# A gated cross-layer with a mixture of experts: its first stage reordered, unit by unit

## The chip, the core and the metric

The kernel runs on one core of a Trainium2 chip. A core has five engines that run side by side, each through its own list of instructions, in order: TensorE (PE, with its weight loads as PEld), VectorE (DVE), ScalarE (ACT), GpSimd (POOL) and SyncE (SP), which issues transfers. They meet in semaphores: an instruction waits until a counter has reached a value. The metric is the device time of one execution in microseconds (us).

## What is computed

There are 4 batches of 512 tokens with 512 features. A first layer takes the normalised tokens through two int8-like linears with smoothing (rounded values, float arithmetic); a second takes the result, normalised again, through one shared and 16 routed experts, of which each token uses four.

```python
def _smooth_quant_linear(x, w):
    amax_x = jnp.max(jnp.abs(x), axis=0)
    amax_w = jnp.max(jnp.abs(w), axis=0)
    s = jnp.sqrt(jnp.maximum(amax_x, EPS) / jnp.maximum(amax_w, EPS))
    xs, ws = x / s, w * s
    x_scale = jnp.maximum(jnp.max(jnp.abs(xs), axis=-1, keepdims=True), EPS) / QMAX
    w_scale = jnp.maximum(jnp.max(jnp.abs(ws), axis=-1, keepdims=True), EPS) / QMAX
    x_q = jnp.clip(jnp.round(xs / x_scale), -QMAX, QMAX)
    w_q = jnp.clip(jnp.round(ws / w_scale), -QMAX, QMAX)
    return x_q @ w_q.T * x_scale * w_scale.T

def _expert_forward(xe, guw, dw):                # one batch with its own weights
    gate, up = jnp.split(_smooth_quant_linear(xe, guw), 2, axis=-1)
    return _smooth_quant_linear(jax.nn.silu(gate) * up, dw)
...
x = x + jnp.tanh(g_xattn[0]) * _L0_xattn_ref(_layernorm(x), fside_BxS2xS2_0, ctx_1024)
x = x + jnp.tanh(g_ffn[0]) * _L0_ffn_ref(_layernorm(x), ...)   # shared expert + top 4 of 16
```

## The kernel before

A batch is four row tiles of 128 tokens. The program has two stages. The first one goes through the 4 batches: linear 1 (`L=1`, 512 features in, gate and up of 256 each out), linear 2 (`L=2`, 256 in, 512 out), the residual, the second normalisation, the router, the row number of every token for each of its experts, the scatter of the normalised rows into a buffer in memory, and the shared expert on 16 row tiles (`t`). The second stage, the routed one, takes 79 tiles of scattered rows through the expert that each belongs to, while GpSimd refills the experts' weights, and gathers the results.

A linear goes so on the engines. TensorE transposes weights and x column chunk by column chunk (`w_columns`, `x_columns`) into two PSUM banks (0 and 1 for linear 1, 2 and 3 for linear 2); VectorE takes the maximum of each (`column_max`) and from them the ratio, whose root ScalarE takes (`smooth_root`); TensorE spreads the smoothing vector over the partitions (`smoothing`); ScalarE copies it to `s_row` (`copy_s`), with which GpSimd multiplies the weights in place (`smoothed_weights`); VectorE multiplies x by the inverse and takes row maxima and scales of both (`smooth_and_scale`, lines 1160 to 1170). ScalarE scales and rounds (`over_scale`), TensorE transposes, ScalarE copies to bf16 (`quantised_copy`): first the four tiles of the weights, then the four of x. Then the products (`quantised_mm`). For linear 1 ScalarE reads them out with the scale of x (`first_out`), GpSimd multiplies by the scale of the weights in two halves and, after the SiLU on ScalarE (`silu_gate`), joins gate and up (`hidden_rows`, lines 489 and 494). That gives `xa2`, the gated activations a, the x of linear 2. For linear 2 VectorE reads out (`second_out`), GpSimd adds the residual (`residual`).

`xa1` and `wa1` (x and weights of linear 1), `xa2`, `wa2` and `hid` exist once. SyncE loads the next x when the statistics of the batch before are done, and the next weights when the transposes of the four weight tiles of the batch before are done (`wq_t1`, `wq_t2`).

The order is a loop over seven steps, the same for all engines. In step `i`, linear 1 of batch `i` and linear 2 of batch `i - 1` run side by side with normalisation, router and the first two shared tiles of batch `i - 2`; the last two shared tiles of a batch come a step later. What stands where in a step is written out by hand for each engine:

```python
            for i in range(STEPS):
                first, second, shared, late = parts(i)
                ...
                if second:
                    second_out(i - 1)
                if shared and i <= B:
                    choose(b)
                ...
                elif shared:
                    place_rows(b)
```

On a shared tile, `c1` are TensorE's products with the two hidden matrices (each value split into a high and a low part, so 24 products), `a1`, `sh_product` SiLU and product, `c2`, `a2`, `sh_low` transpose and split, `c3` the 9 output products, `sh_add` the sum. `fill` is what GpSimd does for the weights of one expert: transfers for the high halves, three subtractions for the low ones, and the loads of the next expert. ScalarE also issues nine transfers that clear the result buffer (`clear_results`).

Of the kernel before, what the change touches and what calls it, by code (L numbers as in the profile page):

```python
# [41 lines left out]
def flamingo_moe(nc, x, w_gate_up, w_down, g_xattn, g_ffn, gate_w, gate_b, w1_shared, w2_shared,  # L42
# [28 lines left out]
    with ExitStack() as ctx:  # L71
# [104 lines left out]
        for L, k in LINEARS.items():  # L176
# [67 lines left out]
            "logits_by_expert logits_copied logits "  # L244
            "tanh_ready taken_ready prefix rows_ready scattered dve_chain pool_chain "
# [5 lines left out]
        s = {n: sem("s_" + n) for n in names}  # L251
        tile_in = [sem(f"s_tile_in{i}") for i in range(2)]
# [17 lines left out]
        STEPS = B + 3  # L270

        def parts(i):

            return i < B, 1 <= i <= B, 2 <= i <= B + 1, i >= 3

# [4 lines left out]
        def _(sp):  # L282
# [5 lines left out]
            def load_batch(b):  # L288
                xb = x_rows[bass.ds(b, 1)].rearrange("a p r d -> (a p) r d")
                sp.dma_start(acc[:, bass.ds(b * ROWS * D, ROWS * D)].rearrange(  # L290
                    "p (r d) -> p r d", r=ROWS), xb).then_inc(s["x_loaded"], 16)
# [11 lines left out]
            sp.wait_ge(s["consts"], 1)  # L303
            load_down(0)
            with sp.Fori(1, B, 1) as b:
                sp.wait_ge(s["ln_var1"], b)
                load_batch(b)
                sp.wait_ge(s["wq_t1"], ROWS * b)
                load_weights(b)
                sp.wait_ge(s["wq_t2"], ROWS * b)  # L310
                load_down(b)


# [48 lines left out]
        def _(pool):  # L362
# [109 lines left out]
            load_hidden(0, w1_shared)  # L472
            load_hidden(1, w3_shared)
            load_out(w2_shared)

            def smoothed_weights(b, L):

                k = wide[L]
                pool.wait_ge(s[f"s_copied{L}"], b + 1)
                g.tensor_tensor(wa[L][:, :, :], wa[L][:, :, :],  # L480
                                s_row[L][:, :].unsqueeze(1).to_broadcast([P, ROWS, k]),
                                ALU.mult).then_inc(s[f"ws_ready{L}"], 1)

            def hidden_rows(b):

                pool.wait_ge(s["wsc_e1"], b + 1)
                pool.wait_ge(s["mm_e1"], ROWS * b + ROWS)
                for at, ready in ((0, "gate_half"), (I, "up_half")):
                    g.tensor_tensor(hid[:, :, at:at + I], hid[:, :, at:at + I],  # L489
                                    wscale1[:, at:at + I].unsqueeze(1).to_broadcast([P, ROWS, I]),  # L490
                                    ALU.mult).then_inc(s[ready], 1)
                pool.wait_ge(s["up_half"], b + 1)
                pool.wait_ge(s["silu_gate"], b + 1)
                g.tensor_tensor(xa2[:, :, :], hid[:, :, 0:I], hid[:, :, I:2 * I],
                                ALU.mult).then_inc(s["a_ready"], 1)

            def residual(b):

                for r in range(ROWS):
                    pool.wait_ge(s["mm_e2"], ROWS * b + r + 1)  # L500
                    t = b * ROWS + r
                    g.tensor_tensor(acc_tile(t), out2[r], acc_tile(t),
                                    ALU.add).then_inc(s["x1_done"], 1)

            def scatter(b, these):
                pool.wait_ge(s["rows_ready"], b + 1)
                for j in these:
                    g.indirect_dma_start(  # L508
# [984 lines left out]
```

## Time and profile before

| | |
|---|---|
| median of 3 runs | 990.17 us (986.36 to 993.12) |
| the profiled execution | 990.58 us, its span 989.0 us |
| granted TensorE clock, mean | 0.908 of full speed |
| PE busy over the span | 817.7 us (83%) |
| PEld | 694.2 us (70%) |
| DVE | 425.3 us (43%) |
| ACT | 297.1 us (30%) |
| POOL | 493.6 us (50%) |

The profile is one execution as the hardware profiler saw it. Busy times are of instructions, without waits; a matmul's end is modelled, so a busy PE is not PE at its peak. A row of a timeline gives start, length, engine, line, operation, `out<-in` with partitions x elements, the number of instructions merged into it, and in brackets the idle time ahead of it with what ended it.

### The profile page before, as it was taken

What the parts mean: (1) busy time and instruction counts of PE and PEld (TensorE: products, weight loads), DVE (VectorE), ACT (ScalarE), POOL (GpSimd) and SP (SyncE); (2) the same over time, 40 slices, a digit from 0 to 9 for tenths busy, and PEclk for the clock granted to TensorE, in tenths of its full rate; (3) what the DMA queues carried; (4) which work ended last, traced back from release to release, by engine and by line L of the source; (5) the groups of instructions that cost most, each with busy time, mean ns of one, the idle gap of its engine ahead of it and who ended that gap; (6) DMA issues with size and microseconds to landing.
All of it is one profiled execution on the core that took longest, in us unless ns stands there. A gap on an engine that the chain in (4) does not pass through costs nothing.

```text
span 989.0 us, 16683 instructions
## 1 busy us (share of the span) xinstructions
PE 817.7 (83%) x4484; PEld 694.2 (70%) x4485; DVE 425.3 (43%) x864; ACT 297.1 (30%) x577; POOL 493.6 (50%) x357
## 2 busy tenths in 40 slices
PE   3647658786685787999999999999789999969992
PEld 3334536664573666988988888989679988768881
DVE  5576673674444456333333333333223333323331
ACT  1527246245323211222222223222122222212220
POOL 2853217323817645205066555065681168688772
PEclk9668767986987999999999999999889999989997
DMA  6683725806214425537279887497884588959999
GB/s 238 205 302 117 277 64 182 321 21 251 103 32 146 176 110 185 169 91 239 69 245 268 251 248 249 122 273 238 247 273 153 144 248 237 253 128 210 219 175 261
DMA packets 89258, 191.43 MB, mean 194 GB/s; under 512 B 7536, under 2 KB 26992, under 8 KB 89232
## 3 DMA queue, kind: packets, MB, share of 16 engines
q0 software_dynamic: 44800, 108.74, 40.3%
q1 hardware_dynamic: 33920, 61.13, 18.7%
q10 hardware_dynamic: 10512, 21.23, 5.8%
q8 instruction: 14, 0.23, 0.1%
q14 instruction: 12, 0.10, 0.0%
HBM read 85.43 MB, written 67.76 MB: 155 GB/s over the span
## 4 chain that ended last, share of the span: by engine, by line
PE 60%; POOL 11%; DVE 10%; ACT 7%; issue 7%; ACTq 2%; DMA 0%; DVEq 0%; POOLq 0%; SPq 0%
PE bank L594 33%; PE bank L611 14%; PE bank L602 3%; POOL acc L564 2%; PE bank L831 2%; POOL dispatched L508 2%; PE bank L698 2%; PE bank L716 2%; POOL ring_lo L431 2%; ACTq L1057 1%; DVE xr_lo L1419 1%; PE bank L739 1%; POOL hid L489 1%; POOL wa L480 1%; ACT xr_hi L887 1%
## 5 line engine op out<-in xcount | busy, mean ns | idle before, releaser
L594 PE MATMUL bank<-ring_hi,xr_hi 128*128 x632 | 170.1, 351 | 31.9 <-DVE xr_lo L1419 31.6
L594 PE MATMUL bank<-ring_lo,xr_hi 128*128 x632 | 155.5, 328 | 0.0
L594 PE MATMUL bank<-ring_hi,xr_lo 128*128 x632 | 155.4, 327 | 0.0
L594 PEld LDWEIGHTS bank<-ring_hi,xr_hi 128*128 128x128 f32 x632 | 107.0, 192 | 57.4 <-issue 57.3
L431 POOL TENSOR_TENSOR ring_lo<-raw,ring_hi 128x1408 fp32r<-128x1408 f32 x34 | 109.2, 3211 | 59.5 <-DMA ring_hi<-raw 59.2
L887 ACT ACTIVATE ht_hi<-bank 128x384 fp32r<-128x384 f32 x95 | 46.7, 492 | 270.0 <-PE bank L602 270.0
L611 PE MATMUL bank<-ring_hi,ht_hi 112*128 (+3 forms) x285 | 121.7, 427 | 5.8 <-DVE acc L1212 4.5
L1428 DVE TENSOR_TENSOR ht_lo<-bank,ht_hi 128x384 fp32r<-128x384 f32 x79 | 44.0, 557 | 177.6 <-ACT ht_hi L887 177.6
L611 PE MATMUL bank<-ring_lo,ht_hi 112*128 (+3 forms) x285 | 113.3, 398 | 0.0
L594 PEld LDWEIGHTS bank<-ring_hi,xr_lo 128*128 128x128 f32 x632 | 113.0, 191 | 0.0
L594 PEld LDWEIGHTS bank<-ring_lo,xr_hi 128*128 128x128 f32 x632 | 113.0, 191 | 0.0
L564 POOL DMA_INDIRECT acc<-expert_out,out_row x64 | 99.2, 1550 | 27.5 <-issue 23.4
L611 PE MATMUL bank<-ring_hi,ht_lo 112*128 (+3 forms) x285 | 112.9, 396 | 0.0
L446 POOL DMA_DIRECT2D ring_hi<-raw x34 | 26.6, 804 | 169.5 <-PE bank L594 158.3
L1433 DVE TENSOR_TENSOR h<-h,bank 128x352 f32<-128x352 f32 x79 | 41.2, 521 | 100.1 <-ACT h L887 100.1
L1419 DVE TENSOR_TENSOR xr_lo<-bank,xr_hi 128x512 fp32r<-128x512 f32 x79 | 54.6, 691 | 66.4 <-ACT xr_hi L887 66.4
L508 POOL DMA_INDIRECT dispatched<-xn,row_u x48 | 47.6, 991 | 58.0 <-DVE row_u L1286 44.4
L1444 DVE TENSOR_SCALAR y_out<-bank,tile_weight 128x512 f32<-128x512 f32 x79 | 59.2, 750 | 34.0 <-PE bank L611 32.8
L480 POOL TENSOR_TENSOR wa<-wa,s_row 128x2048 f32<-128x2048 f32 (+1 forms) x8 | 27.6, 3461 | 91.4 <-ACT s_row L887 91.4
L887 ACT ACTIVATE h<-bank 128x352 f32<-128x352 f32 x79 | 36.7, 465 | 112.4 <-PE bank L594 112.4
L887 ACT ACTIVATE xr_hi<-bank 128x512 fp32r<-128x512 f32 x79 | 47.3, 599 | 65.4 <-PE bank L831 31.9
L611 PEld LDWEIGHTS bank<-ring_hi,ht_hi 112*128 112x128 f32 (+1 forms) x285 | 54.3, 190 | 16.7 <-issue 7.5
(183 smaller groups left out, 1329.5 us busy)
## 6 DMA issues: line engine op xcount, KB each, us to landing
ring_hi<-raw POOLq DMA_DIRECT2D x34, 704.0 KB, 6.0
raw<-in_L_ffn_w_routed_dram POOLq DMA_DIRECT2D x32, 704.0 KB, 6.1
x_in<-dispatched SPq DMA_DIRECT2D x79, 264.0 KB, 4.0
expert_out<-zero_rows ACTq DMA_DIRECT2D x9, 2304.0 KB, 13.5
expert_out<-y_out SPq DMA_DIRECT2D x79, 256.0 KB, 4.3
ring_hi<-raw POOLq DMA_DIRECT2D x17, 768.0 KB, 4.5
raw<-in_L_ffn_w_routed_dram POOLq DMA_DIRECT2D x16, 448.0 KB, 4.6
dispatched<-zero_rows SPq DMA_DIRECT2D x1, 4224.0 KB, 15.9
```

The lines of the kernel that those rows point to most:

```text
L431: g.tensor_tensor(lo, raw13[:, :, m, :], hi.bitcast(F32), ALU.subtract).then_inc(s[("ready1", "ready3")[m]], 1)
L480: g.tensor_tensor(wa[L][:, :, :], wa[L][:, :, :], s_row[L][:, :].unsqueeze(1).to_broadcast([P, ROWS, k]), ALU.mult).then_inc(s[f"ws_ready{ ...
L508: g.indirect_dma_start(out=dispatched, out_offset=bass.IndirectOffsetOnAxis(ap=row_u[:, j:j + 1], axis=0), in_=xn2_of(b)[:, j // TOPK, :], ...
L564: g.indirect_dma_start(out=acc_tile(t), out_offset=None, in_=expert_out, in_offset=bass.IndirectOffsetOnAxis(ap=out_row[:, j:j + 1], axis= ...
L594: last = mm(outs[m], half[:, c * P:(c + 1) * P], ring13(w, slot_at, c, m), start=(c == 0 and half is x_hi and w is ring13_hi), stop=(c == ...
L602: last = transpose(into[0:size, c * P:(c + 1) * P], act[:, at:at + size], ident[:, :])
L611: last = mm(into[:, :], half[0:size, c * P:(c + 1) * P], ring2(w, slot_at, c), start=(n == 0), stop=(n == 8))
L887: return nc.scalar.activation(out, in_, ACT.Copy)
L1419: v.tensor_tensor(xr_lo[k][:, :], bank[2 + k][:, :], xr_hi[k][:, :].bitcast(F32), ALU.subtract).then_inc(s["xr_lo_s"], 1)
L1428: v.tensor_tensor(ht_lo[1 - k][:, :], bank[6][:, 0:len(HC) * P], ht_hi[1 - k][:, :].bitcast(F32), ALU.subtract).then_inc(s["d_lo"], 1)
L1433: v.tensor_tensor(h1[k][:, :], h1[k][:, :], [bank[5], bank[1]][k][:, 0:H], ALU.mult).then_inc(s["d_prod"], 1)
L1444: v.tensor_scalar(y_out[1 - k][:, :], bank[7][:, :], tile_weight[:, bass.ds(t - 1, 1)], None, ALU.mult).then_inc(s["d_y_e"], 1)
```

## The change

The first stage is written as units of one row tile or one column chunk, and the loop over steps is replaced by one list of units for each engine, written out over all batches. Beside the order these things change:

- x is quantised before the weights, and the scales of x and of the weights are taken apart (`x_scales`, `w_scales`), the latter in two halves for linear 1.
- The product of linear 1 is read out by VectorE with both scales in one instruction (`first_out`); SiLU runs by row tile, and VectorE joins gate and up (`gated`). GpSimd's `hidden_rows` is gone.
- GpSimd multiplies the weights by `s_row` in four pieces (linear 1) or two (linear 2).
- SyncE issues the loads of x of all batches at the start. The wait for `consts` stands later, ahead of the zero rows of the dispatch buffer.
- The loads of the shared expert's weights stand behind the first smoothed weights on GpSimd, and the fill of the first routed expert behind the scatters of batch 2.
- The logits are transposed into bank 4 instead of bank 6.

Cut to its core:

```diff
             load_batch(0)
             load_weights(0)
-            sp.wait_ge(s["consts"], 1)
+            load_batch(1)
             load_down(0)
-            with sp.Fori(1, B, 1) as b:
-                sp.wait_ge(s["ln_var1"], b)
-                load_batch(b)
+            load_batch(2)
+            load_batch(3)
+            for b in range(1, B):
                 sp.wait_ge(s["wq_t1"], ROWS * b)
                 load_weights(b)
                 sp.wait_ge(s["wq_t2"], ROWS * b)
                 load_down(b)
...
-            def hidden_rows(b):
...
+            for r in range(4):
+                smoothed_weights(0, 1, r)
+            fill_shared()
+            for r in range(2):
+                smoothed_weights(0, 2, r)
...
+            def x_scales(b, L):
+
+                k = wide[L]
+                dve.wait_ge(s[f"bc_i{L}"], b + 1)
+                link(v.tensor_tensor(xa[L][:, :, :], xa[L][:, :, :],
+                                     bank[2 * L - 1][:, 0:k].unsqueeze(1).to_broadcast(
+                                         [P, ROWS, k]), ALU.mult))
+                link(v.tensor_reduce(small[L]["row_max"][:, 0, :], xa[L][:, :, :], AX.X, ALU.max,
+                                     apply_absolute_value=True))
+                row_scales(b, "x", L)
...
+            def first_out(b, r):
+                if r == 0:
+                    dve.wait_ge(s["wsc_e1"], b + 1)
+                dve.wait_ge(s["mm1"], ROWS * b + r + 1)
+                v.scalar_tensor_tensor(hid[:, r, :], bank[1 - r % 2][:, :],
+                                       small[1]["q_scale"][:, 0, r:r + 1], wscale1[:, :],
+                                       ALU.mult, ALU.mult).then_inc(s["mm_e1"], 1)
+
+            def gated(b, r):
+                dve.wait_ge(s["silu_gate"], ROWS * b + r + 1)
+                if b and r == 0:
+                    dve.wait_ge(s["x1_done"], ROWS * b)
+                v.tensor_tensor(xa2[:, r, :], hid[:, r, 0:I], hid[:, r, I:2 * I],
+                                ALU.mult).then_inc(s["a_ready"], 1)
```

The lists place the units so. On GpSimd, behind the shared fill of batch 0 (`xa_106` is `xa2`, `wa_100` is `wa1`, `wa_105` is `wa2`, `lin_out` and `xa_106` also hold the output of linear 2), there was:

```order
L462 TENSOR_TENSOR ring_lo<-raw_70,ring_hi 128x1536
L413 DMA raw_70<-in_L_ffn_w_routed_dram 112x2x512
L415 DMA raw_70<-in_L_ffn_w_routed_dram 128x512
L489 TENSOR_TENSOR hid<-hid,wscale_99 128x4x256 x2
L494 TENSOR_TENSOR xa_106<-hid 128x1024
L480 TENSOR_TENSOR wa_105<-wa_105,s_row_111 128x1024
L480 TENSOR_TENSOR wa_100<-wa_100,s_row_101 128x2048
L502 TENSOR_TENSOR acc<-lin_out,acc 128x512 x2
```

And there is now:

```order
L455 TENSOR_TENSOR ring_lo<-raw_70,ring_hi 128x1536
L406 DMA raw_70<-in_L_ffn_w_routed_dram 112x2x512
L408 DMA raw_70<-in_L_ffn_w_routed_dram 128x512
L471 TENSOR_TENSOR wa_105<-wa_105,s_row_111 128x512 x2
L471 TENSOR_TENSOR wa_100<-wa_100,s_row_101 128x512 x4
L477 TENSOR_TENSOR acc<-lin_out,acc 128x512 x2
```

The three products on the hidden rows are gone, and the two products on the weights have become six pieces.

On ScalarE, in linear 1 of batch 0 (`q_inv_123` holds the inverse scales), the weights came first:

```order
L887 ACTIVATE s_row_101<-bank 128x512
L919 ACTIVATE wa_100<-wa_100,q_inv_123 128x512 x2
L928 ACTIVATE wq_t_104<-bank 128x4x128
L919 ACTIVATE wa_100<-wa_100,q_inv_123 128x512
L928 ACTIVATE wq_t_104<-bank 128x4x128
L919 ACTIVATE wa_100<-wa_100,q_inv_123 128x512
L928 ACTIVATE wq_t_104<-bank 128x4x128
L919 ACTIVATE xa_98<-xa_98,q_inv_123 128x512
```

Now all four tiles of x (`xa_98`) come ahead of them:

```order
L1078 ACTIVATE s_row_101<-bank 128x512
L1093 ACTIVATE std_116<-mean_var_115,eps_ln 128x4
L1113 ACTIVATE xa_98<-xa_98,q_inv_123 128x512 x4
L1122 ACTIVATE xq_t_103<-bank 128x4x128
L1113 ACTIVATE wa_100<-wa_100,q_inv_123 128x512
L1122 ACTIVATE xq_t_103<-bank 128x4x128
```

The weights' tiles move from the head of the quantising to its end, and with them the transposes that release `wa1`.

On VectorE, the scores of batch 0 (`score`) stood behind the scales of linear 1 of batch 2 and the read-out of linear 2 of batch 1:

```order
L1163 TENSOR_REDUCE row_max_121<-xa_98 128x4
L1166 TENSOR_REDUCE row_max_121<-wa_100 128x4
L1168 TENSOR_SCALAR q_scale_122<-row_max_121 128x8
L1170 RECIPROCAL q_inv_123<-q_scale_122 128x8
L1200 TENSOR_TENSOR h_0_92<-h_0_90,bank 128x352
L1180 SCALAR_TENSOR_TENSOR lin_out<-bank,q_scale_132,wscale_110 128x512 x2
L1180 SCALAR_TENSOR_TENSOR xa_106<-bank,q_scale_132,wscale_110 128x512 x2
L1219 TENSOR_SCALAR score<-score 128x64
L1220 TENSOR_TENSOR score<-score,bias_e 128x64
```

Now they stand behind `gated` of batch 1, ahead of the scales of linear 1 of batch 2 and of linear 2 of batch 1:

```order
L1547 TENSOR_TENSOR xt_lo<-bank,xt_hi 128x512 x2
L1532 TENSOR_TENSOR xa_106<-hid 128x256 x2
L1547 TENSOR_TENSOR xt_lo<-bank,xt_hi 128x512 x2
L1532 TENSOR_TENSOR xa_106<-hid 128x256 x2
L1463 TENSOR_REDUCE amax_118<-bank 128x1 x2
L1439 BN_STATS stats_114<-acc 128x6 x4
L1442 BN_AGGR mean_var_115<-stats_114 128x2 x4
L1574 TENSOR_SCALAR score<-score 128x64
L1575 TENSOR_TENSOR score<-score,bias_e 128x64
```

The row numbers of a batch, and with them its scatters and its shared tiles, thus come about half a layer earlier in the lists.

## Rows read from the trace of the kernel before

**Rows 1.** Stretches: bounds, length, busy us of PE, PEld, DVE, ACT, POOL; granted clock, DMA.
```profile
0.00:387.00 387.00, 264.70 (x1328) 195.89 (x1329) 217.40 (x467) 144.07 (x262) 177.43 (x149) 0.81 0.48 168
387.00:989.00 602.00, 552.97 (x3156) 498.30 (x3156) 207.85 (x399) 152.99 (x315) 316.14 (x209) 0.97 0.76 210
63.00:121.00 58.00, 36.64 (x180) 22.71 (x178) 39.25 (x68) 27.57 (x53) 18.88 (x10) 0.74 0.59 216
121.00:209.00 88.00, 66.55 (x325) 49.30 (x323) 50.71 (x110) 38.15 (x66) 35.23 (x26) 0.75 0.45 160
209.00:292.00 83.00, 61.46 (x301) 45.65 (x299) 43.25 (x86) 34.53 (x62) 35.82 (x26) 0.81 0.30 111
345.00:387.00 42.00, 32.59 (x186) 26.78 (x183) 24.90 (x70) 5.01 (x11) 18.25 (x18) 1.00 0.32 117
```

**Rows 2.** Timeline of TensorE at the first routed tile.
```profile
387.18 0.59 PE L594 MATMUL bank<-ring_hi,xr_hi 128*128 x2 [1.58 <-DVE xr_lo L1419]
```

**Rows 3.** Timeline of GpSimd: start us, us, line, operation, idle time before it.
```profile
48.27 4.65 POOL L489 TENSOR_TENSOR hid<-hid,wscale 128x1024 f32<-128x1024 f32 x2 [0.47 <-ACT hid L954]
53.00 2.34 POOL L494 TENSOR_TENSOR xa<-hid 128x1024 f32<-128x1024 f32 x1
63.93 6.81 POOL L480 TENSOR_TENSOR wa<-wa,s_row 128x1024 f32<-128x1024 f32 x2 [8.59 <-ACT s_row L887]
...
99.69 2.34 POOL L494 TENSOR_TENSOR xa<-hid 128x1024 f32<-128x1024 f32 x1
...
267.38 2.34 POOL L494 TENSOR_TENSOR xa<-hid 128x1024 f32<-128x1024 f32 x1
...
292.87 1.60 POOL L446 DMA_DIRECT2D ring_hi<-raw  x2
...
310.15 0.59 POOL L415 DMA_DIRECT2D raw<-in_L_ffn_w_routed_dram  x1
```

**Rows 4.** Timeline of VectorE.
```profile
26.24 2.29 DVE L1163 TENSOR_REDUCE row_max<-xa 128x4 f32<-128x2048 f32 x1
...
67.57 3.19 DVE L1168 TENSOR_SCALAR q_scale<-row_max 128x8 f32<-128x8 f32 x1
...
77.70 0.17 DVE L1168 TENSOR_SCALAR q_scale<-row_max 128x8 f32<-128x8 f32 x1
...
81.21 1.41 DVE L1180 SCALAR_TENSOR_TENSOR xa<-bank,q_scale,wscale 128x512 f32<-128x512 f32 x2
...
308.30 1.60 DVE L1180 SCALAR_TENSOR_TENSOR xa<-bank,q_scale,wscale 128x512 f32<-128x512 f32 x2 [0.47 <-PE bank L716]
...
355.88 0.17 DVE L1286 CAST row_u<-row_f 128x16 uint32<-128x16 f32 x1
```

**Rows 5.** Timeline of ScalarE; ACTq is its queue of transfers.
```profile
32.76 1.33 ACT L919 ACTIVATE wa<-wa,q_inv 128x512 f32<-128x512 f32 x2 [7.39 <-DVE q_inv L1170]
...
43.02 0.60 ACT L928 ACTIVATE xq_t<-bank 128x512 bf16<-128x512 f32 x1 [0.50 <-PE bank L698]
...
50.66 6.29 ACTq L993 DMA_DIRECT2D expert_out<-zero_rows  x3
```

**Rows 6.** Groups by line and shape, 0 to 394 us: busy us, mean ns | idle before.
```profile
L1135 DVE TENSOR_REDUCE amax<-bank 128x1 f32<-128x512 f32 x48 | 31.3, 685 | 21.5 <-PE bank L619 21.3
L1112 DVE BATCH_NORM_STATS2 stats<-acc 128x6 f32<-128x512 f32 x32 | 19.7, 678 | 7.7 <-DMA dispatched<-xn,row_u 5.7 <-DMA acc<-in_x_dram 1.9
L502 POOL TENSOR_TENSOR acc<-lin_out,acc 128x512 f32<-128x512 f32 x8 | 10.0, 1280 | 15.5 <-DVE lin_out L1180 9.6 <-DVE row_u L1286 5.9
L919 ACT ACTIVATE xa<-xa,q_inv 128x256 f32<-128x256 f32 x16 | 8.2, 511 | 0.0
L1180 DVE SCALAR_TENSOR_TENSOR xa<-bank,q_scale,wscale 128x512 f32<-128x512 f32 x8 | 5.9, 749 | 1.8 <-PE bank L716 1.4
L1261 DVE TENSOR_TENSOR onehot<-rank,iota_k 128x256 f32<-128x256 f32 x4 | 1.7, 426 | 0.1
```

**Rows 7.** Transfers: out<-in, queue, count, KB each, median us from issue to landing.
```profile
wa<-in_fside_BxS2xS_dram SPq DMA_DIRECT2D x4, 1024.0 KB, 6.4
```

More of the change, by code:

```diff
@@ new lines, in _ @@
+            gated(0, 0)
+            first_out(0, 3)
+            for r in range(1, 4):
+                gated(0, r)
+            w_max(1, 1, 0)
+            x_max(0, 2, 0)
+            w_max(1, 1, 1)
+            x_max(0, 2, 1)
+            ratio(0, 2)
+            for c in range(2, 4):
+                w_max(1, 1, c)
+            for c in range(4):
+                x_max(1, 1, c)
+            ratio(1, 1)
+            smooth(0, 2)
+            smooth(1, 1)
+            x_scales(0, 2)
+            w_scales(0, 2, 1)
@@ new lines, in _ @@
+            x_scales(1, 1)
+            for r in range(2):
+                w_scales(1, 1, r)
+            for r in range(4):
+                second_out(0, r)
+            w_max(1, 2, 0)
+            ln_apply(2, 1)
+            ln_stats(0, 2)
+            w_max(1, 2, 1)
+            for r in range(2):
+                first_out(1, r)
+            ln_apply(0, 2)
+            for r in range(2, 4):
+                first_out(1, r)
+            for r in range(2):
+                normed_low(0, r)
@@ new lines, in _ @@
+            for r in range(2):
+                gated(1, r)
+            for r in range(2, 4):
+                normed_low(0, r)
+            for r in range(2, 4):
+                gated(1, r)
+            for c in range(2):
+                w_max(2, 1, c)
+            ln_stats(3, 1)
+            choose(0)
+            weights_and_ranks(0)
+            add_prefix(0)
+            rows(0)
+            for c in range(2):
+                x_max(1, 2, c)
+            ratio(1, 2)
+            sh_product(0)
@@ new lines, in _ @@
+            for r in range(1, 3):
+                gated(2, r)
+            first_out(2, 3)
+            sh_low(2)
+            gated(2, 3)
+            sh_add(1)
+            for c in range(2):
+                x_max(2, 2, c)
+            choose(1)
+            weights_and_ranks(1)
+            w_max(3, 1, 0)
+            add_prefix(1)
+            rows(1)
+            w_max(3, 1, 1)
+            ratio(2, 2)
+            for c in range(2, 4):
+                w_max(3, 1, c)
+            for c in range(2):
+                x_max(3, 1, c)
@@ new lines, in _ @@
+            normed_low(2, 3)
+            first_out(3, 3)
+            sh_add(5)
+            gated(3, 3)
+            sh_low(7)
+            for c in range(2):
+                x_max(3, 2, c)
+            ratio(3, 2)
+            choose(2)
+            weights_and_ranks(2)
+            smooth(3, 2)
+            sh_add(6)
+            add_prefix(2)
+            rows(2)
+            sh_product(8)
+            x_scales(3, 2)
+            w_scales(3, 2, 1)
+            sh_add(7)
+            sh_product(9)
```

1197 lines of the change are left out of this document (800 added, 397 removed), and 6 rows, old and new, of the table names.

## The prediction

> **What bounds the kernel now.** I read the busy time by stretch first, to see which engine fills which stage [rows 1]. The routed stage begins with the first routed product at 387.2 us [rows 2]; behind it TensorE is busy for 553 of 602 us, and the change touches nothing there. The first stage is another case: in its 387 us TensorE is busy for 264.7 us, VectorE for 217.4, GpSimd for 177.4 and ScalarE for 144.1. No engine fills it. So it is bound by waits from one engine to the next, and a new order can shorten it. The chain of waits and the timelines of the engines then gave the places. The reader is to see three. GpSimd multiplies the hidden rows and joins gate and up behind the last product of layer 1: 4.65 and 2.34 us in batch 0, and again in each batch [rows 3]. The scale of the down weights on VectorE takes 3.19 us in batch 0, and about as much in batches 1 and 2, where the other one takes 0.17 [rows 4]; it ends at 70.76, when the GpSimd product that runs beside it ends (70.74, [rows 3]). ScalarE spends 6.29 us on issuing three zero writes [rows 5].
>
> I follow the stage by seven points of the old trace. The gated activations a are ready at 55.3 us in batch 0, 102.0 in batch 1 and 269.7 in batch 3 (the ends of L494, [rows 3]); layer 2 has been read out at 82.6 in batch 0 and at 309.9 in batch 3, and the row numbers of batch 3 are known at 356.1 (the ends of L1180 and L1286, [rows 4]); the routed stage begins at 387.2 [rows 2]. The profiled execution took 990.58 us, 0.04% over the median of 990.17, with 1.6 us outside its span of 989.0. The sum is made against 990.6.
>
> **Batch 0, layer 1: a ready at 50.5 instead of 55.3.** Behind the last read-out of a product stand 4.65 + 2.34 = 7.0 us on GpSimd [rows 3]. They go. In their place stand, for the last row tile, a SiLU of 128x256 and gated, a product of 128x256; first_out costs what the old read-out did (0.75 on VectorE, as L1180, for 0.69 on ScalarE). The trace has neither of the two in this form. Each lies between 0 and 2.34, the whole old join; I take the rows they are nearest to, ScalarE's 128x256 pass (0.51) and VectorE's 128x256 product (0.42) [rows 6]. With three handoffs of 0.2 and the table load beside the products that is 1.5, and 5.5 are won. Ahead of it some is lost: the normalisation stands behind three column maxima, so the x columns end two maxima later, 1.7 (0.69 and a handoff each, [rows 6]); two column maxima of layer 2 and the statistics of batch 1 stand ahead of x_scales, 1.4 + 2.7 + 0.4, less 1.2 in which VectorE waited anyway, 3.3. Against that ScalarE waits for the scale of x alone, which ends on VectorE at 28.5 [rows 4], and not for that of the weights (32.76, [rows 5]): 4.2. Net 0.8 late.
>
> **Batch 0, layer 2: read out at 79.5 instead of 82.6.** The weights' buffer is released last now, since x is quantised first. The load goes out near 42.5, when the last transposes end, and lands 6.4 later [rows 7], at 49. Both layers' column maxima queue behind it on VectorE: ten at 0.83, to 58; small steps and the spread take an estimated 3, to 61. Then three zero writes (6.29, [rows 5]) and one copy stand on ScalarE: 68. Sixteen passes at 0.51 or less [rows 6], taken as 7.3, one scale and four read-outs at 0.75 end at 79.5. The 3.19 us block shrinks to at most one piece of the split product, a quarter of some 4.5 us [rows 3]; here it lies beside the zero writes and wins nothing of its own.
>
> **Batch 1: a ready at 97 instead of 102.0.** Quantising takes 11 us, as from 32.76 to 43.6 [rows 5], begins near 75.5 and the products take 4; first_out (4 x 0.75), a normalisation, low halves and gated (4 x 0.42) on VectorE end some 6.5 later.
>
> **From a of batch 1 to a of batch 3: 142 us instead of 168.** Here the old order held choose and the row numbers of a batch behind layer 2 of the next, and the shared tiles behind both; the new one puts them between the units of the layers. VectorE's work in the stage becomes 217.4 [rows 1] + 16 x 0.75 (first_out, from ScalarE) + 16 x 0.42 (gated, from GpSimd) - 9 (the three blocks, shortened) = 227, so 57 a batch, 114 for two. Its busy share decides. The upper end is 1.0, 114 us. The lower end is the best that the old order reached in a mixed stretch, 39.25 of 58 = 0.68 [rows 1]: 168 us, just as now. I take 0.80, a little nearer the lower end, because TensorE has 66.6 + 61.5 = 128 us of work in the two old stretches, 90% of 142 at the clock granted there, 0.75 and 0.81 [rows 1]. a of batch 3 is then ready at 239.
>
> **The rest.** Layer 2 of batch 3 takes 27.5 instead of 40.2: column maxima, choose, weights and rows (16 on VectorE), quantising 7.5, products and read-out 4. To the row numbers of batch 3 it is 37.5 instead of 46.2: residual 5 [rows 6], normalisation 6, low halves, a shared product and the router 8.3, scores 3.5, choose to rows 7.3, one shared tile between them 4.4, and 3 for waits; these are estimates from the same steps of the old order. From there to the routed stage 31.1 stay: the scatters, their landing, the first load. fill of the first expert now stands behind batch 2's scatters and ahead of batch 3's. It takes 18 us (292.87 to 310.74, [rows 3]) and ends some 5 us before these rows are known; if that cover is gone, each microsecond counts in full, since 16 scatters are queued behind it. Loading x of all batches at once is costed at nothing: x used to be waited for during 1.9 us in all [rows 6].
>
> Sum: 239 + 27.5 + 37.5 + 31.1 = 335.1 instead of 387.2, 52 less: 990.6 - 52 = **939 us**. GpSimd also loses 28 us of work (7.0 in each batch), but it was no bound.
>
> **A rule against it.** The rows show a VectorE instruction with one tensor input that a GpSimd product holds up [rows 3, 4]. The Trainium skill, page "SBUF — State Buffer", section "Who interferes with whom", has this block, and says that a VectorE instruction with two SBUF inputs contends with a GpSimd instruction that reads SBUF. gated is one, and in batch 0 it would run beside fill's subtractions. No run here shows it for such a product. By the rule up to two subtractions of 3.2 us would be added, and the sum would be 945.
>
> **Rivals.**
> - *Nearly no gaps on VectorE*: at a share of 1.0 the middle takes 114 us, the routed stage begins at 307, and the time is 910. For it: an order of small units. Against it: TensorE's 128 us would have to shrink, which takes full clock. Chance 0.13.
> - *The waits only change hands*: on engines that run in order, a shared tile ahead of a layer's step delays it as the step once delayed the tile. At 0.68 the middle takes 168 as before, and only the ends win: routed stage at 361, 964 us. For it: VectorE's share is 0.58 and 0.52 in the two old stretches [rows 1]. Chance 0.22.
> - *The change does nothing to the time*: the middle stays, and the late release of the weights shows three times (5 us each, half of quantising) with 6.4 us of blocks in batch 0: 26 - 21 = 5 us won, 985. Against it: only the first reload is followed at once by its columns. Chance 0.08.
> - *Slower by TensorE's clock*: products spread among transposes could leave TensorE at its lower level, 1.2 GHz. It did 264.7 us of work at a mean of 0.81 [rows 1]; at 0.5 that is 429, 42 more than the whole stage, 1032 us. It decides below a mean of 0.55. For it: 0.74 and 0.75 were granted where TensorE was busy for 63% and 76%. Against it: no stretch lies below that, and 1.00 is granted where shared tiles stand alone at the end. Chance 0.07.
>
> **The numbers.** The likeliest case has 0.50 and its own range is 922 to 955. Faster by over 1% (below 980; 1% is about what a measurement of this kernel can tell from no change): 0.50 + 0.13 + 0.22 = 0.85. Within 1%: 0.08. Slower: 0.07. The range of 903 to 974 leaves out the last two cases and the tails of the first two rivals, 0.2 in all.
>
> **What would show it.** Gated activations near 50.5, 97 and 239 us; VectorE's share between the last two near 0.8; no 3 us scale left; a few us of TensorE's waiting for the first reload of the weights; the first routed product near 335 us, and 602 us behind it as before. I am wrong if VectorE's and TensorE's shares in the middle stay where they are, if the granted clock falls there, or if the routed stage grows.

## The result, and the profile after

The changed kernel takes 924.18 us (median of 4 runs, 917.78 to 925.52) for 989.76 of the kernel before: a ratio of 0.9325, 95% interval 0.927 to 0.9379. It is faster, by 65.6 us. The profiled execution took 923.15 us, with a span of 921.5. Below, "after" is this kernel, and each ratio is to the kernel before, run beside it, with its 95% interval.

The points of the prediction, in us from the start of the span, and the length of the routed stage:

| point | before | predicted | after |
|---|---|---|---|
| a ready, batch 0 | 55.3 | 50.5 | 52.7 |
| layer 2 read out, batch 0 | 82.6 | 79.5 | 82.7 |
| a ready, batch 1 | 102.0 | 97 | 103.3 |
| a ready, batch 3 | 269.7 | 239 | 232.2 |
| layer 2 read out, batch 3 | 309.9 | 266.5 | 259.9 |
| row numbers, batch 3 | 356.1 | 304 | 293.1 |
| first routed product | 387.2 | 335.1 | 322.9 |
| routed stage | 601.8 | 602 | 598.6 |

Up to a of batch 1 nothing is won. The gain lies between a of batch 1 and a of batch 3 (129.0 us for 167.7) and behind that, up to the routed stage (90.7 for 117.5). The stretches of after, which answer to [rows 1], with the same middle stretch of the kernel before ahead of them (length, busy us of PE, PEld, DVE, ACT and POOL, granted clock of TensorE, DMA share, GB/s):

```profile
102.00:270.00 168.00, 122.63 (x597) 89.86 (x598) 93.19 (x199) 71.89 (x127) 69.75 (x51) 0.76 0.48 173
```
```profile
0.00:103.00 103.00, 54.65 (x270) 39.30 (x272) 76.65 (x139) 41.84 (x81) 38.71 (x51) 0.78 0.64 215
103.00:232.00 129.00, 106.08 (x639) 86.17 (x637) 104.89 (x231) 66.53 (x127) 56.62 (x52) 0.92 0.62 227
0.00:323.00 323.00, 234.95 (x1329) 186.94 (x1330) 244.12 (x520) 132.55 (x257) 150.99 (x152) 0.88 0.57 202
323.00:921.00 598.00, 552.95 (x3156) 498.50 (x3156) 204.80 (x397) 152.62 (x315) 317.28 (x210) 0.97 0.77 211
```

In the middle VectorE's share rises from 0.55 to 0.81 (104.89 of 129). TensorE does more matmuls there (639 for 597) in 106 us and not 123, since its granted clock rises from 0.76 to 0.92.

The lines that answer to [rows 2 to 5], from the timelines of TensorE, VectorE, GpSimd and ScalarE's queue:

```profile
322.93 0.59 PE L609 MATMUL bank<-ring_hi,xr_hi 128*128 x2 [1.58 <-DVE xr_lo L1926]
...
44.20 3.58 DVE L1532 TENSOR_TENSOR xa<-hid 128x256 f32<-128x256 f32 x1
47.70 0.74 DVE L1524 SCALAR_TENSOR_TENSOR hid<-bank,q_scale,wscale 128x512 f32<-128x512 f32 x1
48.36 4.34 DVE L1532 TENSOR_TENSOR xa<-hid 128x256 f32<-128x256 f32 x3
...
44.33 3.16 POOL L424 TENSOR_TENSOR ring_lo<-raw,ring_hi 128x1408 fp32r<-128x1408 f32 x1
48.96 3.46 POOL L455 TENSOR_TENSOR ring_lo<-raw,ring_hi 128x1536 fp32r<-128x1536 f32 x1
...
63.35 6.15 ACTq L1172 DMA_DIRECT2D expert_out<-zero_rows  x3
```

GpSimd's 4.65 and 2.34 us behind layer 1 [rows 3] are gone, and gated stands in their place (L1532). Its median is 0.42 us, as taken, but two of its four in batch 0 are held up by GpSimd's subtractions, 3.58 and about 3.6 us. The chain of waits of after shows three more things, of which the sum had only the first zero writes (start, duration, what):

```profile
63.84 0.69 ACTq L1172
64.56 4.95 ACTq L1172
...
77.32 8.13 DMA wa<-in_ctx_dram
...
121.17 0.76 ACTq L1172
121.96 5.15 ACTq L1172
...
146.22 6.16 DMA wa<-in_ctx_dram
...
202.94 10.03 DMA wa<-in_ctx_dram
...
280.42 2.97 DVE score L1574
284.82 3.46 DVE top_at L1584
```

These are the issue of the zero writes, twice; the load of the next down weights (wa from ctx), three times; and two small steps of choose(3), for which 0.19 and 0.17 us were enough in batch 2, beside the subtractions of the first expert's fill. Each was taken away or moved in a run of its own.

### The profile page after: what moved, and what is told of

It is laid out like the page before. It is cut to its first block, busy times and chain, and to the rows that moved or that the text cites. A ratio compares the mean times of both kernels' runs of the same rounds, so it can differ in the third digit from the quotient of the medians.

```text
span 921.5 us, 16740 instructions
## 1 busy us (share of the span) xinstructions
PE 787.9 (85%) x4484; PEld 685.4 (74%) x4485; DVE 448.9 (49%) x916; ACT 285.2 (31%) x572; POOL 468.3 (51%) x361
## 4 chain that ended last, share of the span: by engine, by line
PE 63%; DVE 11%; POOL 7%; ACT 5%; issue 5%; DMA 4%; ACTq 3%; SPq 0%; DVEq 0%; POOLq 0%
PE bank L609 36%; PE bank L626 15%; PE bank L1022 3%; PE bank L617 3%; DMA wa<-in_ctx_dram 3%; POOL acc L579 3%; PE bank L634 2%; POOL dispatched L483 2%; PE bank L719 2%; DVE amax L1463 1%; POOL ring_lo L424 1%; ACTq L1172 1%; ACTq L1380 1%; DVE xr_lo L1926 1%; PE bank L737 1%
## 5 line engine op out<-in xcount | busy, mean ns | idle before, releaser
L626 PEld LDWEIGHTS bank<-ring_hi,ht_lo 112*128 112x128 f32 (+1 forms) x285 | 53.5, 188 | 12.5
```

What stands on the lines that cost most here:

```text
L626: last = mm(into[:, :], half[0:size, c * P:(c + 1) * P], ring2(w, slot_at, c), start=(n == 0), stop=(n == 8))
```

## The experiments: the order, or the parts

The theory: the gain is the order in which each engine takes small units of the steps, which fills VectorE and TensorE in the middle. The rival: the parts that came with it (hidden rows on VectorE, x first, cut products, x at once) are the gain.

**One part in the old order.** The kernel before, with the hidden rows on VectorE, at the end of a step, and off GpSimd.

```diff
-                if first:
-                    hidden_rows(i)
...
+                if first:
+                    first_out(i)
                 if i + 1 < B:
                     norm(i + 1, 1, xa1, "xn_ready")
+                if first:
+                    gated(i)
```

> The kernel before, in its old order, with one part of the change: the hidden rows. The read-out of layer 1 with both scales and the product of gate and up stand on VectorE by row tile, SiLU by row tile on ScalarE, and GpSimd's hidden rows are gone. Theory (the gain is the order of the units): the 7.0 us on GpSimd become some 1.5 in each batch, at most 22 us in all, of which batches 0 and 1, whose next columns wait for a, surely show theirs; the old middle stays. 968 to 982 us, VectorE's share between a of batch 1 and a of batch 3 below 0.65. Rival (the gain is the work moved off GpSimd): most of the 66 us, 945 us or less.

Measured: 993.21 us, ratio 1.0032 (1.0008 to 1.0056). Not even the 8 us came that were the least of the theory: the part alone wins nothing. Yet a is sooner, by 4.2 us in batch 0, 3.1 in batch 1 and 9.0 in batch 3 (51.1, 99.0 and 260.7). What follows gives it back: the row numbers are known 3.2, 4.2, 2.2 and 6.1 us later than before. The stretch between a of batch 1 and of batch 3, and two waits (us in total, times, longest):

```profile
99.00:261.00 162.00, 113.26 (x568) 82.10 (x569) 101.20 (x215) 65.10 (x122) 51.40 (x40) 0.79 0.47 172
```
```profile
DVE hid L1154 <- PE bank L701: 20.6, 13, 10.2
DVE stats L1089 <- DMA dispatched<-xn,row_u: 10.8, 2, 5.7
```

VectorE now waits in its own order for the products of layer 1 (20.6 us), and the statistics behind it wait 10.8 us for the scatters of the batch before (5.7 in [rows 6]). The wait changed hands, as the prediction's second rival said of the whole change.

**All parts in the old order.** As that, and x quantised first, the smoothing products cut by row tiles, the shared weights loaded behind the first of them, x at once.

```diff
             load_weights(0)
-            sp.wait_ge(s["consts"], 1)
+            load_batch(1)
             load_down(0)
-            with sp.Fori(1, B, 1) as b:
-                sp.wait_ge(s["ln_var1"], b)
-                load_batch(b)
+            load_batch(2)
+            load_batch(3)
...
-                    rows, scaled, t_done = ((wa[L], f"wt{L}", f"wq_t{L}") if n < ROWS else
-                                            (xa[L], f"xs{L}", f"xq_t{L}"))
+                    rows, scaled, t_done = ((xa[L], f"xs{L}", f"xq_t{L}") if n < ROWS else
+                                            (wa[L], f"wt{L}", f"wq_t{L}"))
...
+                for n in range(LINEARS[L]):
+                    part = wa[L][:, n * rows:(n + 1) * rows, :]
```

> The kernel before, in its old order of whole steps, with every part of the change except the order: hidden rows on VectorE as in the first run, x quantised ahead of the weights with scales of their own, GpSimd's smoothing products cut by row tiles, the shared weights loaded behind the first of them, x of all batches loaded at once. Theory (order): about the time of the first run, 960 to 985 us, and the remaining 35 to 60 us to the changed kernel are the order alone. Rival (the parts together, and the order only lets them show): 940 us or less.

Measured: 987.4 us, ratio 0.9966 (0.9945 to 0.9986), just above the theory's upper end. All parts together win 3 us in the old order. The other 63 us to after come only with the order. In it the parts count too, as the next two runs show. The stretches (between a of batch 1 and of batch 3, and the whole first stage):

```profile
99.80:254.50 154.70, 113.23 (x566) 82.67 (x567) 99.70 (x226) 64.94 (x122) 52.53 (x48) 0.78 0.48 173
...
0.00:385.40 385.40, 266.01 (x1329) 198.18 (x1330) 236.31 (x520) 135.51 (x258) 152.48 (x153) 0.82 0.48 169
```

VectorE has nearly the work of after here (236 us for 244), and TensorE the same matmuls, but in 266 us and not 235: the clock stays at 0.82.

**The join back on GpSimd.** After, with the 16 products of gate and up on GpSimd.

```diff
+            def gated(b):
+                for r in range(ROWS):
+                    pool.wait_ge(s["silu_gate"], ROWS * b + r + 1)
+                    g.tensor_tensor(xa2[:, r, :], hid[:, r, 0:I], hid[:, r, I:2 * I],
+                                    ALU.mult).then_inc(s["a_ready"], 1)
...
             fill_shared()
+            gated(0)
```

> The changed kernel with one part undone: the product of gate and up (16 of 128x256) stands on GpSimd again, by row tile, behind the fill of the shared weights in batch 0 and ahead of the scatters in the others. Theory (order; the move is worth little): in batch 0 a is ready some 4 us later, since the products wait for the fill that ends at 52.4; in the others 1 to 2 us each, partly covered: 926 to 934 us. The blocked products of VectorE (3.2 us each, two of them) go, which gives some of it back. Rival (the moved work is the gain): 940 us or more.

Measured: 932.52 us, ratio 0.9408 (0.9385 to 0.943), within the theory. In batch 0 the join waits for the fill and a is ready at 57.5, 4.8 later than in after; it is 2.9, 5.0 and 5.5 later in the others. So in the new order a piece of the move that won nothing in the old one is worth 8 us (the read-out with both scales stays on VectorE here).

**Weights first.** After, with the weights quantised ahead of x, as before the change; the last scale of batches 2 and 3, and one smoothing product, had to move ahead of the read-outs.

```diff
-                which, w, t, ready = (("x", 0, xa[L], f"xs{L}") if n < ROWS else
-                                      ("w", 1, wa[L], f"wt{L}"))
+                which, w, t, ready = (("w", 1, wa[L], f"wt{L}") if n < ROWS else
+                                      ("x", 0, xa[L], f"xs{L}"))
```

> The changed kernel with the weights quantised ahead of x again, as before the change (the last scale of the weights of batches 2 and 3, and for batch 3 the last smoothing product, moved ahead of the read-outs and residuals that they would wait for in a ring). It undoes one part. Prediction's theory (ScalarE waits for the weights' scale, 4.2 us later than x's in batch 0, and the early release of the weights gives some of it back): between 924 and 940 us. Rival (the late release of the weights costs more than x first wins): 922 or less.

Measured: 939.99 us, ratio 0.9493 (0.9459 to 0.9527), the theory's end. ScalarE's first quantising instruction of this kernel, its waits for scales, and the same waits of after:

```profile
34.24 2.56 ACT L1111 ACTIVATE wa<-wa,q_inv 128x512 f32<-128x512 f32 x4 [7.39 <-DVE q_inv L1495]
...
ACT wa L1111 <- DVE q_inv L1495: 24.9, 6, 7.8
```
```profile
ACT xa L1113 <- DVE q_inv L1497: 10.9, 2, 6.3
```

It starts at 34.2 and not at 31.06, as the weights' scale stands behind GpSimd's smoothing, and 24.9 us are waited for scales and not 10.9. The late release of the weights, which x first brings, is cheaper than that. (Part of the 16 us may be the three moved units.)

x at once was not tried alone in the new order: the statistics of batch 2 stand ahead of layer 1 of batch 0 there, so a load that waits for the batch before would wait for itself. It is a condition of the order.

## The experiments: what still waits in the new order

**A second buffer for the down weights.** After, with the down weights of odd batches in an unused buffer of the same size, so that they are loaded a batch ahead.

```diff
+        def wa_of(b, L):
+            return spare if L == 2 and b % 2 else wa[L]
...
+            load_down(1)
             for b in range(1, B):
...
-                sp.wait_ge(s["wq_t2"], ROWS * b)
-                load_down(b)
+                if b + 1 < B:
+                    sp.wait_ge(s["wq_t2"], ROWS * b)
+                    load_down(b + 1)
```

> The changed kernel with a second buffer for the down weights, in space that is allocated and unused, so that they are loaded a batch ahead and TensorE's next columns don't wait for a buffer that is released last. Theory (late release is on the path): the chain of the changed kernel has 8.1, 6.2 and 10.0 us of this load, and TensorE's waits for it are 8.5 us; 8 us or so are won, 912 to 919 us. Rival (the waits change hands, as TensorE's next steps wait for ScalarE's copies and VectorE's scales anyway): less than 3 us, 921 to 925.

Measured: 915.98 us, ratio 0.9236 (0.9205 to 0.9268): 8 us, the theory. a of batch 3 is ready at 219.5, 12.7 sooner. The down load is gone from the chain and from TensorE's waits, and the zero writes stay on its chain (60.5 to 66.2 and 113.6 to 120.3 us). The late release was real, and dearer at wa2 than at wa1. But 3.2 of the 12.7 us come in batch 0, ahead of the first late load: a is ready there at 49.5, since gated is held up once and not twice.

```profile
45.27 2.59 DVE L1542 TENSOR_TENSOR xa<-hid 128x256 f32<-128x256 f32 x1
48.44 1.08 DVE L1542 TENSOR_TENSOR xa<-hid 128x256 f32<-128x256 f32 x3
```

VectorE reads out the products 1.1 us later here (42.72 for 41.65), and its last three products are done before the third subtraction begins (49.14). The kernels below with the second buffer and an unchanged fill have it so too, while the run with the moved zero writes alone has not.

**The zero writes moved.** After, with their three groups where ScalarE was idle.

```diff
             for r in range(4):
                 silu_gate(0, r)
+            for part in range(0, 3):
+                clear_results(part)
             smooth_root(0, 2)
             smooth_root(1, 1)
             copy_s(0, 2)
-            for part in range(0, 3):
-                clear_results(part)
```

> The changed kernel with its three groups of zero writes where ScalarE was idle: behind the SiLU of batch 0 (49 us), behind the scores of batch 0 (108) and of batch 1 (172). Theory (their issue is on the chain: 5.6 us at 63.8 and 5.9 at 121.2; the third group is not on it): 9 to 11 us won, 913 to 916 us. Rival (the steps behind wait for the rest anyway, and the waits change hands): less than 4 us, 920 to 925.

Measured: 916.35 us, ratio 0.924 (0.9205 to 0.9275): 8 us, just short of the theory's 9. The zero writes are off its chain, and so is the load of the down weights, which nothing in this edit touched. The transfer rows of after and of this kernel (out<-in, queue, count, KB each, median us from issue to landing):

```profile
wa<-in_ctx_dram SPq DMA_DIRECT2D x4, 512.0 KB, 9.1
```
```profile
wa<-in_ctx_dram SPq DMA_DIRECT2D x4, 512.0 KB, 4.1
```

The load lands 5 us sooner when the 6.9 MB of zeros are not written beside it: while the load of batch 1 was in flight, the DMA engines were busy for 0.95 of the time in after (77.3 to 85.5 us) and for 0.41 here (75.7 to 79.9). So part of what the second buffer won is won here too.

**Both.** After, with the two edits above.

> The changed kernel with the second buffer for the down weights and the moved zero writes together. Each won 8 us alone (915.98 and 916.35 for 924.18). Theory (two different waits on one chain, so they add): 906 to 911 us, first routed product near 301. Rival (behind one of them stands the other, so that they overlap): 913 to 917.

Measured: 912.5 us, ratio 0.9199 (0.9172 to 0.9226): 11.7 of the 16, and the first routed product at 311.5 and not at 301. That is where it stands with the buffer alone (311.3) and 1.0 sooner than with the moved writes alone (312.5): by the profiles the two together win in the first stage hardly more than one of them (each profile is of one of the slower executions of its kernel). The rival was nearer. Part of the two is the same wait, as the row of 4.1 us shows. ScalarE's queue and the chain show the rest:

```profile
48.75 11.40 ACTq L1182 DMA_DIRECT2D expert_out<-zero_rows  x3
...
49.24 0.71 ACTq L1182
49.98 10.18 ACTq L1182
```

The issue takes 11.4 us at this place for 6.15 at the old one. In the kernel with the moved writes alone it did so too, but a came at 52.4 and hid it; here a comes at 49.7, the square root of layer 2 is wanted sooner, and it is queued behind the issue.

**The zero writes on SyncE**, with the second buffer; clear_results issues on SyncE there. The edit against the kernel with the buffer:

```diff
                 load_weights(b)
+                sp.wait_ge(s["consts"], 1)
+                for part in range(3 * b - 3, 3 * b):
+                    clear_results(part)
                 if b + 1 < B:
```

> The changed kernel with the second buffer for the down weights and the nine zero writes issued by SyncE, three behind each reload of the layer-1 weights, so that ScalarE issues none. In the kernel with the moved writes on ScalarE the three took 11.4 us to issue and stood on the chain from 49 to 60 us. Theory (the issue holds ScalarE, wherever it stands; SyncE has nothing that waits): a of batch 1 some 5 us sooner than there (97.4), 904 to 909 us. Rival (the loads of weights, now behind the zero writes in one queue, come late): 912 us or more.

Measured: 910.94 us, ratio 0.9211 (0.9175 to 0.9247). This can't be told from the kernel with both; the theory's 904 to 909 did not come as a median. In its profile no issue is left on the chain and the first routed product is at 308.1, 3.3 sooner; but that profile is of one of its faster executions (907.14), and that of the kernel with both is of its slowest one (915.09). Both stand some 1.3% below after and are the fastest kernels here.

**The shared weights' fill earlier.** After, with these weights loaded once the first layer-1 weights have landed.

```diff
             def fill_shared():
-                load_hidden(0, w1_shared)
-                load_hidden(1, w3_shared)
-                load_out(w2_shared)
                 fill(0, 0, free, free, load_routed(0))
...
+            pool.wait_ge(s["wa1_loaded"], 16)
+            wait_alone()
+            load_hidden(0, w1_shared)
+            load_hidden(1, w3_shared)
+            load_out(w2_shared)
             for r in range(4):
                 smoothed_weights(0, 1, r)
             fill_shared()
```

> The changed kernel with the shared weights loaded when the first layer-1 weights have landed (11 us) and not behind their smoothing (28.8), so that the three subtractions of the fill, now at 40.6 to 52.4 us, end some 7 us sooner. Theory (VectorE's product of two SBUF inputs is blocked beside a GpSimd subtraction): gated(0,0) and gated(0,1), 3.6 us beside 3.2 us subtractions, shrink to 0.42, a of batch 0 is ready at 46 to 48 and not at 52.7, and as this lies on the chain 4 to 6 us are won: 917 to 921 us. Rival (what is behind waits for something else, such as the zero writes or the reload of the weights): a is sooner, the time is not, 922 to 926.

Measured: 925.2 us, ratio 0.9347 (0.9311 to 0.9384): no gain, and a of batch 0 at 54.5, later. Not as the rival had it either. VectorE and GpSimd of this kernel:

```profile
33.49 2.78 DVE L1497 TENSOR_SCALAR q_scale<-row_max 128x4 f32<-128x4 f32 x1
38.61 7.06 DVE L1458 TENSOR_SCALAR xa<-acc,mean_var,rstd 128x512 f32<-128x512 f32 x4 [2.06 <-PE bank L721]
51.75 0.41 DVE L1534 TENSOR_TENSOR xa<-hid 128x256 f32<-128x256 f32 x1
...
33.09 3.15 POOL L424 TENSOR_TENSOR ring_lo<-raw,ring_hi 128x1408 fp32r<-128x1408 f32 x1 [2.63 <-DMA ring_hi<-raw]
36.78 3.20 POOL L424 TENSOR_TENSOR ring_lo<-raw,ring_hi 128x1408 fp32r<-128x1408 f32 x1
41.44 3.48 POOL L455 TENSOR_TENSOR ring_lo<-raw,ring_hi 128x1536 fp32r<-128x1536 f32 x1
```

gated takes its 0.41 now, but a scale takes 2.78 and the normalisation of batch 1 7.06 us for 1.98. The block only met other work.

**The first expert's fill apart.** After, with its copies ahead of batch 2's scatters, and its subtractions behind batch 3's residual.

```diff
+            copies_first()
             for j in range(9):
                 scatter(2, j)
             for r in range(4):
                 residual(3, r)
+            subtractions_first()
             for j in range(9, 16):
                 scatter(2, j)
-            fill_first()
```

> The changed kernel with the fill of the first expert apart: its copies ahead of the scatters of batch 2, its three subtractions behind the residual of batch 3, ahead of the last seven scatters of batch 2. Theory (the subtractions at 276.3 to 288.2 us block choose(3): a scale of 2.96 and a cast of 3.46 us for 0.18): these shrink, the rows of batch 3 are known some 6 us sooner, at 287, and the time is 917 to 920 us. Rival (the subtractions then block the normalisation of batch 3 beside which they stand, or the scatters of batch 2 end too late): 922 to 927.

Measured: 927.68 us, ratio 0.936 (0.9328 to 0.9393): the rival. choose(3) is free (a scale of 0.20), but the normalisation of batch 3 takes 8.4 us for four tiles (2.1 in after), and the rows are known at 297.4, 4.3 later.

**Fill behind a.** As the kernel with both, and the subtractions of the shared fill wait for all of a of batch 0.

```diff
+                if isinstance(n, int) and n == 0:
+                    pool.wait_ge(s["a_ready"], ROWS)
                 split_hidden(n, slot, 0)
```

> As the kernel with the second buffer and the moved zero writes, and the three subtractions of the shared weights' fill wait until all of a of batch 0 is ready. Then they stand beside column maxima, which read PSUM. Theory (what is blocked is VectorE work from SBUF to SBUF, so the place decides): gated takes 0.42 us for all, a of batch 0 is ready at 46 to 47, column maxima keep their 0.69, and at most the small steps of the ratio are held up by 3 us: 0 to 5 us less than the kernel without it. Rival (column maxima are blocked too, or the blocks only change places as in the two runs that moved the fills): the same time or more.

Measured: 914.04 us, ratio 0.9224 (0.9198 to 0.9251), the same as without it. a is ready at 47.6, as expected, and then:

```profile
47.72 3.15 POOL L430 TENSOR_TENSOR ring_lo<-raw,ring_hi 128x1408 fp32r<-128x1408 f32 x1 [9.80 <-DVE xa L1544]
51.42 3.16 POOL L430 TENSOR_TENSOR ring_lo<-raw,ring_hi 128x1408 fp32r<-128x1408 f32 x1
...
47.56 2.71 DVE L1475 TENSOR_REDUCE amax<-bank 128x1 f32<-128x512 f32 x4
51.14 3.47 DVE L1492 TENSOR_TENSOR ratio<-amax 128x2 f32<-128x2 f32 x1
60.19 3.10 DVE L1492 TENSOR_TENSOR ratio<-amax 128x4 f32<-128x4 f32 x1
```

Four column maxima, which read PSUM, keep their 0.68 us beside the first subtraction. A product of two numbers per partition (0.16 us alone) takes 3.47 beside the second. What is blocked is not told by the size, and here two small steps took the place of gated. Nor do the operands alone tell it: in after the row maxima of x, a reduction from SBUF, keep their 2.29 us beside GpSimd's products on the weights. In the kernel before they took as long with no GpSimd instruction beside them (second block).

```profile
70.39 2.29 DVE L1507 TENSOR_REDUCE row_max<-xa 128x4 f32<-128x2048 f32 x1
70.23 4.95 POOL L471 TENSOR_TENSOR wa<-wa,s_row 128x512 f32<-128x512 f32 x4 [3.92 <-ACT s_row L1078]
```
```profile
73.19 2.29 DVE L1163 TENSOR_REDUCE row_max<-xa 128x4 f32<-128x2048 f32 x1
```

**The subtractions in pieces**, on the kernel with both.

```diff
-                g.tensor_tensor(lo, raw13[:, :, m, :], hi.bitcast(F32),
-                                ALU.subtract).then_inc(s[("ready1", "ready3")[m]], 1)
+                for c in range(KC):
+                    last = g.tensor_tensor(lo[:, c, :], raw13[:, c, m, :],
+                                           hi[:, c, :].bitcast(F32), ALU.subtract)
```

> As the kernel with the second buffer and the moved zero writes, and the subtractions of every fill (128x1408 and 128x1536, 3.2 to 3.5 us) are cut into four and three pieces (0.8 and 1.15 us). Theory (a VectorE instruction waits for the end of the one GpSimd instruction beside it): gated and the steps of choose(3) wait 0.8 us for each piece and not 3.2; where several instructions follow each other each can be held up again, so 2 to 8 us less than the kernel without it; the routed stage keeps its length. Rival (GpSimd keeps the port from piece to piece, or the pieces block more instructions): the same time or more.

Measured: 916.98 us, ratio 0.9269 (0.9241 to 0.9297): 4.5 us more than without it, the rival by the time. By its profile the first stage is 3.7 us shorter (307.8), as the theory has it, and the routed stage as long (601.8); but the profiled execution was the fastest of six (911.54 to 921.73), and that of the kernel without it the slowest of its six. The loss is in executions that left no trace, so where it lies stays open.

## Why the prediction was right, and where it was not

Predicted were 939 us, a range of 903 to 974, and 0.85 for faster; measured were 924. By its steps:

- **No engine fills the first stage, so an order can shorten it: right, and shown.** With all parts and the old order the gain is 3 us; with the new order it is 66.
- **a of batch 0 (50.5; 52.7).** The step failed in two terms that nearly cancel. The start was mis-sized: first_out begins at 41.65, 3.1 sooner than the old read-out and not 0.8 late. The first layer-1 weights are waited for less (first column maximum at 12.4 for 14.5), and from the first quantising instruction to the first read-out it takes 10.6 us for 12.0. And gated was priced at 0.42 for each; two were blocked, 6.4 us in all (3.58 for 0.42, and 4.34 for 1.08). The rule that stood beside the sum, of the Trainium skill, page "SBUF — State Buffer", section "Who interferes with whom", holds: it gave two subtractions, and the trace has two. That section also says that `tensor_scalar` and `cast` can take a mode that contends, and that `tensor_reduce` never contends on trn2. The traces agree: beside a subtraction the `tensor_scalar` on the scores took 2.96 us and a cast 3.45 in after, while column maxima kept 0.68 in the run with the fill behind a, and the row maxima above their 2.29. The prediction had a row of the blocked scale [rows 4], but used the rule for gated alone; choose(3) paid 6 us.
- **Layer 2 of batch 0 (79.5; 82.7) and a of batch 1 (97; 103.3).** The zero writes were on the path as said (6.29 taken, 5.6 on the chain). What failed is the late release: it was looked for at the layer-1 weights, where TensorE did not wait after batch 0. It was the down weights, whose next columns TensorE has in its order between two transposes: 8.1 us, and again twice. The buffer run puts the price of the three at 8 us at most, since 3 us of what it won came in batch 0 in another way.
- **The middle (142; 129.0).** The share of 0.80 came out (0.81), in part by luck, since two terms beside it were mis-sized. VectorE's work: 57 us a batch was a mean over the whole stage, and this stretch has 52. TensorE's, the reason why no larger share was taken: it was held for nearly full (128 us at a clock of 0.75 and 0.81) and took 106, for its clock rose to 0.92. That TensorE's work would have to shrink was the first rival's condition, and in part it came. The fourth rival named the clock and had the sign wrong: in this order it rose. What in the order raised it is not shown.
- **VectorE's work in the stage (227; 244).** The blocks were said to shrink by 9 us. One scale became two, and the 16 of them take 10.5 us, as much as the 8 before (10.7); gated takes 12.6 for 6.7, choose(3) 6 more: they grew. The groups of before, then of after, in the first stage (busy us, mean ns | idle before):

```profile
L1168 DVE TENSOR_SCALAR q_scale<-row_max 128x8 f32<-128x8 f32 x8 | 10.7, 1333 | 0.3
```
```profile
L1495 DVE TENSOR_SCALAR q_scale<-row_max 128x4 f32<-128x4 f32 x16 | 10.5, 659 | 0.6
L1532 DVE TENSOR_TENSOR xa<-hid 128x256 f32<-128x256 f32 x16 | 12.6, 819 | 0.4 <-ACT hid L1137 0.3
```

- **The tail.** Layer 2 of batch 3 27.5, measured 27.6; to the row numbers 37.5, measured 33.3, of which 6 were blocked; to the routed stage 31.1, measured 29.8. The cover of the first fill held, it ends some 3 us ahead of the row numbers.
- **The routed stage (602; 598.6).** In the fourteen profiles of this study it takes 596.3 to 605.5 us, so its 3.2 us are no part of the change, and the first stage alone stands for 64.3.

The errors up to a of batch 1 (+6.3) and those behind it (-13.0, -4.2, -1.3) sum to 12 us at the first routed product. That the 6.3 us lost early hide a third of the 18.5 that the later steps won beyond the forecast is luck. Of the rivals none is the case as a whole. "The waits only change hands" is what the parts do in the old order.

## What to carry to other kernels

Where engines wait for each other in turn and none is full, try the order by small units first, and price it by the share that the fullest engine can reach, with its work counted in that very stretch; parts that shorten one engine's step may be worth nothing until the order lets the next step start. Two edits that each win 8 us may win by the same wait: here both came to 12, and in the profiled first stage to no more than the better one. A long GpSimd instruction from SBUF to SBUF is worth placing beside VectorE work that reads PSUM, but first look at every small VectorE step of that stretch, since a step of two numbers is held up as long as a large one.

## What the runs showed of the hardware

- Beside a GpSimd subtraction of 3.2 us, VectorE's products of two SBUF inputs (128x2 too: 3.47 us for 0.16), its scales and normalisations and its casts from SBUF took up to 3.5 us; column maxima and read-outs from PSUM kept their time (0.68 and 0.75 us). Row maxima from SBUF kept theirs (2.29) beside GpSimd's products on the weights.
- A load of 512 KB landed after 9.1 us beside the zero writes and after 4.1 without them (medians of four).
- The issue of the same three 2304 KB zero writes held a queue for 3.7 to 11.5 us on ScalarE and for 9.0 to 15.9 on SyncE; longest at 48 and 41 us. In the kernel whose fill waits for a it took 6.2 at 47. Why it is so long there is not shown.
- TensorE's mean clock in the middle was 0.76 before, 0.78 with all parts in the old order, 0.92 after and 0.96 with the second buffer, where its busy share was 0.73, 0.73, 0.82 and 0.83: the same matmuls cost 31 us less in the first stage of after than of the old order with all parts.
